# A graph transformer layer: attention and output projection in a bank each, and a new order of residuals, value copies and up chunks

### Which function is being tuned?

```python
def layer(x, adj_mask):                     # x (64, 128, 256), adj_mask (64, 128, 128)
    nx = layernorm(x) * ln1_g + ln1_b
    q, k, v = nx @ Wq + bq, nx @ Wk + bk, nx @ Wv + bv      # split into 8 heads of 32
    scores = einsum('bqhd,bkhd->bhqk', q, k) / sqrt(32)
    scores = where(adj_mask[:, None], scores, -1e9)
    out = einsum('bhqk,bkhd->bqhd', softmax(scores), v).reshape(B, S, H)
    x = x + out @ Wo + bo
    nx = layernorm(x) * ln2_g + ln2_b
    return x + gelu(nx @ W1 + b1) @ W2 + b2
```

### Which lines change?

Output projection writes bank 6 (WO) and attention keeps bank 7. The down products change places between banks 6 and 7, and the first q product goes from bank 6 to bank 1. On TensorE the first attention of a pass comes after one up chunk and its projection two chunks later; each later attention comes right behind the projection before it. On ScalarE the values 0 and 1 are copied before the exponentials. On VectorE the first oT_lo comes ahead of the statistics of the next group, the first residual ahead of their reciprocal root, and one transpose moves behind the third output of the MLP. GpSimd splits its h_lo work after one chunk and not after two.

```diff
@@ -39,10 +39,12 @@
 
 
 ATT = 7
+WO = 6
+FF_BIAS = 6
 XT = 0
 X2T = 0
-DOWN_BANKS = (6, 7, 6, 7)
-QK_BANKS = (6, 2, 3, 0)
+DOWN_BANKS = (7, 6, 7, 6)
+QK_BANKS = (1, 2, 3, 0)
 V_BANKS = (1, 0, 1, 0)
 BIAS = 4
 SCORES = 2
@@ -298,17 +300,19 @@
                 for b in products:
                     n, c = divmod(b, KC)
                     cols = slice(c * P, (c + 1) * P)
-                    if m is not None and b == 0:
-                        wait(pe, y_ok, Y_START + m * G - 1)
+                    if b == 0:
+                        wait(pe, xT_lo_ok, i * KC + KC)
                     if m is not None and b in (1, 2):
                         wait(pe, h_ok, m * FC + 4 + b)
                     split_mm(ps[:, QK_BANKS[b], :],
                              [(w_hi[:, n, k, cols], w_lo[:, n, k, cols], xT_hi[:, k, :], xT_lo[:, k, :])
-                              for k in range(KC)], lambda: wait(pe, xT_lo_ok, i * KC + KC)).then_inc(pe_qk, 1)
+                              for k in range(KC)]).then_inc(pe_qk, 1)
 
             def values(i, graphs):
 
                 for j in graphs:
+                    if j == 0:
+                        wait(pe, qk_ok, i * 4 + 1)
                     if j == 1:
                         wait(pe, qk_ok, i * 4 + 4)
                     if j >= 2:
@@ -337,9 +341,7 @@
 
             def attend(i, j):
 
-                if j > 0:
-                    wait(pe, x2_ok, i * G + j)
-                else:
+                if j == 0:
                     wait(pe, v_ok, i * 3 + 3)
                     wait(pe, v3_ok, i + 1)
                 wait(pe, pT_in[j], i * 16 + 16)
@@ -354,7 +356,9 @@
 
                 wait(pe, oT_hi_ok, i * G + (j + 1))
                 wait(pe, oT_lo_ok, i * G + (j + 1))
-                split_mm(ps[:, ATT, 0:H], [(oT_hi[:, k, :], oT_lo[:, k, :], w_hi[:, 3, k, :], w_lo[:, 3, k, :])
+                if j > 0:
+                    wait(pe, x2_ok, i * G + j)
+                split_mm(ps[:, WO, 0:H], [(oT_hi[:, k, :], oT_lo[:, k, :], w_hi[:, 3, k, :], w_lo[:, 3, k, :])
                                            for k in range(KC)]).then_inc(pe_wo, 1)
 
             def mlp_transpose(m):
@@ -409,7 +413,7 @@
                 pe.wait_ge(vec2_in, 16 * 3)
                 for f in range(FC):
                     for k in range(KC):
-                        last = pe.matmul(ps[:, DOWN_BANKS[0], f:f + 1], stage_b[:, k, f * P:(f + 1) * P], b2c[:, k:k + 1],
+                        last = pe.matmul(ps[:, FF_BIAS, f:f + 1], stage_b[:, k, f * P:(f + 1) * P], b2c[:, k:k + 1],
                                          start=(k == 0), stop=(k == KC - 1))
                 last.then_inc(ff_mm, 1)
 
@@ -424,23 +428,24 @@
 
             def up_and_attend(i, m, with_next):
                 mlp_up(m, 0)
+                wait(pe, y_ok, Y_START + m * G - 1)
+                attend(i, 0)
                 mlp_up(m, 1)
+                mlp_up(m, 2)
                 wait(pe, y_ok, Y_START + m * G)
-                attend(i, 0)
-                mlp_up(m, 2)
                 project(i, 0)
+                attend(i, 1)
                 mlp_up(m, 3)
-                attend(i, 1)
                 mlp_up(m, 4)
                 project(i, 1)
+                attend(i, 2)
                 mlp_up(m, 5)
-                attend(i, 2)
+                if with_next:
+                    transpose_x(i + 1)
                 mlp_up(m, 6)
                 project(i, 2)
-                if with_next:
-                    transpose_x(i + 1)
+                attend(i, 3)
                 mlp_up(m, 7)
-                attend(i, 3)
 
             def cycle(i):
                 m = i - 1
@@ -483,8 +488,8 @@
                 i, m = NG - 1, NG - 2
                 wait(pe, max_ok, i * G * KC + G * KC)
                 up_and_attend(i, m, False)
+                project(i, 3)
                 mlp_down(m, 0)
-                project(i, 3)
                 wait(pe, x2_ok, i * G + G)
                 mlp_down(m, 1)
                 mlp_down(m, 2)
@@ -566,12 +571,12 @@
                 act.copy(h_hi[:, f, :], h_f32[:, f, :]).then_inc(h_hi_ok, 1)
 
             def softmax(i):
+                value(i, 0)
+                value(i, 1)
                 exps(i, 0, 0)
-                value(i, 0)
+                value(i, 2)
                 exps(i, 0, 1)
-                value(i, 1)
                 exps(i, 1, 0)
-                value(i, 2)
                 exps(i, 1, 1)
                 for j in (2, 3):
                     for c in range(KC):
@@ -582,23 +587,23 @@
                 gelu(m, 0)
                 hidden_hi(m, 0)
                 gelu(m, 1)
+                hidden_hi(m, 1)
                 attn_hi(i, 1)
-                hidden_hi(m, 1)
                 gelu(m, 2)
                 hidden_hi(m, 2)
                 gelu(m, 3)
                 hidden_hi(m, 3)
+                attn_hi(i, 2)
                 gelu(m, 4)
-                attn_hi(i, 2)
                 hidden_hi(m, 4)
                 gelu(m, 5)
+                if with_next:
+                    copy_T(i + 1, xT_hi, XT, pe_xT, xT_hi_ok)
                 hidden_hi(m, 5)
                 gelu(m, 6)
-                if with_next:
-                    copy_T(i + 1, xT_hi, XT, pe_xT, xT_hi_ok)
+                attn_hi(i, 3)
                 hidden_hi(m, 6)
                 gelu(m, 7)
-                attn_hi(i, 3)
                 hidden_hi(m, 7)
 
             def cycle(i):
@@ -744,7 +749,7 @@
                 if j == 0:
                     wait(dve, x2_hat_a_ok, i * 2)
                     wait(dve, x2_res_ok, i * G)
-                dve.tensor_tensor(x2[:, j, :], ps[:, ATT, 0:H], x_res[:, j, :], ALU.add).then_inc(x2_ok, 1)
+                dve.tensor_tensor(x2[:, j, :], ps[:, WO, 0:H], x_res[:, j, :], ALU.add).then_inc(x2_ok, 1)
                 wait(dve, x2_ok, i * G + (j + 1))
                 stats(1, i, j, x2)
 
@@ -805,9 +810,8 @@
                 prob_squares(i, 1)
                 inverse(i, 2, 1)
 
-            def softmax_end(i):
+            def last_inverses(i):
                 inverse(i, 3, 0)
-                prob_squares(i, 2)
                 inverse(i, 3, 1)
 
             def attention_end(i):
@@ -817,23 +821,24 @@
             def cycle(i):
                 m = i - 1
                 prob_squares(i, 3)
+                attn_lo(i, 0)
                 for j in range(G):
                     ln1_stats(i + 1, j)
-                attn_lo(i, 0)
-                rsqrt(0, i + 1)
                 residual(i, 0)
                 attn_lo(i, 1)
+                rsqrt(0, i + 1)
                 residual(i, 1)
                 attn_lo(i, 2)
+                lo_T(i + 1, xT_lo, xT_hi, XT, xT_hi_ok, xT_lo_ok)
                 residual(i, 2)
-                lo_T(i + 1, xT_lo, xT_hi, XT, xT_hi_ok, xT_lo_ok)
                 attn_lo(i, 3)
                 residual(i, 3)
                 attention_end(i)
                 softmax(i + 1, m)
+                last_inverses(i + 1)
                 lo_T(i, x2T_lo, x2T_hi, X2T, x2T_hi_ok, x2T_lo_ok)
                 end(m, 2)
-                softmax_end(i + 1)
+                prob_squares(i + 1, 2)
                 end(m, 3)
 
             def first_cycle():
@@ -842,9 +847,10 @@
                 rsqrt(0, 1)
                 prob_squares(0, 1)
                 inverse(0, 2, 1)
-                softmax_end(0)
+                last_inverses(0)
+                prob_squares(0, 2)
                 dve.wait_ge(ff_mm, 1)
-                dve.tensor_tensor(ff_bias[:, :], ps[:, DOWN_BANKS[0], 0:FC], bff[:, :], ALU.add).then_inc(ff_bias_ready, 1)
+                dve.tensor_tensor(ff_bias[:, :], ps[:, FF_BIAS, 0:FC], bff[:, :], ALU.add).then_inc(ff_bias_ready, 1)
                 lo_T(1, xT_lo, xT_hi, XT, xT_hi_ok, xT_lo_ok)
                 prob_squares(0, 3)
                 for j in range(G):
@@ -852,19 +858,18 @@
                     residual(0, j)
                 attention_end(0)
                 softmax(1, None)
+                last_inverses(1)
                 lo_T(0, x2T_lo, x2T_hi, X2T, x2T_hi_ok, x2T_lo_ok)
-                softmax_end(1)
+                prob_squares(1, 2)
 
             def last_cycle():
                 i, m = NG - 1, NG - 2
                 prob_squares(i, 3)
                 for j in range(G):
                     attn_lo(i, j)
-                    if j < 3:
-                        residual(i, j)
+                    residual(i, j)
+                attention_end(i)
                 finish(m, 0)
-                residual(i, 3)
-                attention_end(i)
                 finish(m, 1)
                 finish(m, 2)
                 lo_T(i, x2T_lo, x2T_hi, X2T, x2T_hi_ok, x2T_lo_ok)
@@ -981,9 +986,9 @@
                 m = i - 1
                 for j in range(G):
                     add_b2(m, j)
-                hidden_lo(m, range(2))
+                hidden_lo(m, range(1))
                 ln1(i + 1)
-                hidden_lo(m, range(2, FC))
+                hidden_lo(m, range(1, FC))
```

### What did one profiled run look like?

The page is one execution under the profiler, slowest core; times in us unless marked ns, Lnnn a source line. Parts: engine busy times, 40 slices in busy tenths (PEclk is TensorE's granted clock), DMA queues, the critical chain, the costliest instruction groups (busy, mean ns, idle before and its releaser), DMA issues.

```text
span 874.2 us, 19635 instructions
## 1 busy us (share of the span) xinstructions
PE 747.1 (85%) x5820; PEld 635.5 (73%) x5820; DVE 472.9 (54%) x2147; ACT 509.4 (58%) x1560; POOL 456.3 (52%) x508
## 2 busy tenths in 40 slices
PE   4647588888899888888988888899888889888988
PEld 4545478677687867777786877878677787867787
DVE  4553655647565565647455564645556464554530
ACT  3431666555756756574666657466655746665623
POOL 2340664644746464564737356473735646373644
PEclk9757698989999999999999898998989899898999
DMA  8044341615335161624424162442516244250610
GB/s 234 2 121 124 80 142 49 204 39 158 109 102 153 42 197 39 189 78 132 135 77 151 40 197 68 132 135 67 161 39 194 73 132 135 59 169 12 188 53 25
DMA packets 86546, 96.99 MB, mean 111 GB/s; under 512 B 18432, under 2 KB 78080, under 8 KB 86528
## 3 DMA queue, kind: packets, MB, share of 16 engines
q1 hardware_dynamic: 83440, 96.63, 36.9%
q10 hardware_dynamic: 3088, 0.14, 0.3%
HBM read 54.80 MB, written 41.94 MB: 111 GB/s over the span
## 4 chain that ended last, share of the span: by engine, by line
PE 52%; DVE 14%; DMA 11%; ACT 8%; issue 7%; SPq 6%; POOL 1%; DVEq 1%; ACTq 0%; POOLq 0%
PE ps L278 32%; DMA blocks_dram<-prob_blocks 10%; ACT prob L548 5%; SPq L208 5%; DVE prob L715 4%; PE ps L334 4%; PE ps L349 4%; PE ps L380 3%; PE ps L382 3%; PE ps L381 3%; DVE st L662 3%; DVE prob_blocks L732 2%; PE ps L285 2%; ACT kT L536 1%; ACT v_sb L542 1%
## 5 line engine op out<-in xcount | busy, mean ns | idle before, releaser
L548 ACT ACTIVATE prob<-prob,row_min 128x128 f32<-128x128 f32 x512 | 198.7, 391 | 100.6 <-DVE row_min L715 100.6
L962 POOL TENSOR_TENSOR prob<-prob,inv_sum 128x512 f32<-128x512 f32 x128 | 133.2, 1042 | 213.3 <-DVE inv_sum L723 208.9
L973 POOL TENSOR_TENSOR h_lo<-prob,h_hi 128x512 fp32r<-128x512 f32 x128 | 162.3, 1296 | 92.3 <-ACT h_hi L566 91.6
L380 PE MATMUL ps<-w_hi,h_hi 128*128 128x256 f32 x512 | 156.0, 305 | 0.5 <-DVE x L747 0.5
L382 PE MATMUL ps<-w_hi,h_lo 128*128 128x256 f32 x512 | 152.5, 298 | 0.1
L381 PE MATMUL ps<-w_lo,h_hi 128*128 128x256 f32 x512 | 152.5, 298 | 0.0
L715 DVE CUSTOM_DVE_ANT_0 prob<-ps,mask 128x128 f32<-128x128 f32 x512 | 112.2, 284 | 47.6 <-PE ps L334 47.6
L278 PE MATMUL ps<-x2T_hi,w_hi 128*128 128x512 f32 x256 | 112.3, 438 | 6.7 <-ACT x2T_hi L530 6.7
L554 ACT CAST oT_hi<-ps 128x256 fp32r<-128x256 f32 x64 | 23.9, 373 | 149.9 <-PE ps L349 149.9
L380 PEld LDWEIGHTS ps<-w_hi,h_hi 128*128 128x128 f32 x512 | 106.9, 209 | 2.7 <-DVE x L747 0.7
L381 PEld LDWEIGHTS ps<-w_lo,h_hi 128*128 128x128 f32 x512 | 106.0, 207 | 0.0
(11 more groups left out here) (85 smaller groups left out, 1511.0 us busy)
## 6 DMA issues: line engine op xcount, KB each, us to landing
blocks_dram<-prob_blocks SPq DMA_DIRECT2D x256, 128.0 KB, 3.0
pT<-blocks_dram SPq DMA_DIRECT2D x64, 512.0 KB, 3.8
x_in<-in_x SPq DMA_DIRECT2D x16, 512.0 KB, 3.7
x_res<-in_x SPq DMA_DIRECT2D x32, 256.0 KB, 3.5
out<-y_out SPq DMA_DIRECT2D x64, 128.0 KB, 3.6
pT<-in_L_gnn_W SPq DMA_DIRECT2D x2, 1024.0 KB, 10.1
adj_in<-in_adj SPq DMA_DIRECT2D x16, 64.0 KB, 3.3
stage_a<-in_L_gnn_Wq SPq DMA_DIRECT2D x1, 256.0 KB, 5.5
```

Source lines behind the costliest of these rows:

```text
L380: pe.matmul(ps[:, bank, 0:H], h_hi[:, f, rows], w2_hi[:, f, :], start=(f == 0), stop=False)
L548: last = act.activation(prob[:, j, h, :], prob[:, j, h, :], ACT.Exp, bias=row_min[:, j, h:h + 1], scale=-1.0, accum_out=row_sum[:, j, h:h ...
L962: nc.gpsimd.tensor_tensor(prob[:, j, hs, :], prob[:, j, hs, :], inv_sum[:, j, hs].unsqueeze(2).broadcast_to([P, R, S]), ALU.mult).then_inc ...
L973: nc.gpsimd.tensor_tensor(h_lo[:, f, :], h_f32[:, f, :], h_hi[:, f, :], ALU.subtract).then_inc(h_lo_ok, 1)
```

### How fast was the old version?

| | |
|---|---|
| time, median of 3 runs | 878.05 us (866.03 to 880.48) |
| the profiled execution: its time, its span | 875.98 us, 874.2 us |
| busy: PE, DVE, ACT, POOL | 747.1, 472.9, 509.4, 456.3 us |
| one loop pass, 393.9 to 444.7 us: length, PE busy, granted clock | 50.8 us, 45.1 us, 0.93 |
| 410.9 to 417.5 us (first projection): PE busy, granted clock | 4.26 us, 0.74 |
| 437.0 to 445.5 us (values): PE busy, granted clock | 5.87 us, 0.80 |
| stores of blocks, 128 KB: count, median from issue to landing | 256, 3.0 us |
| loads of pT, 512 KB: count, median from issue to landing | 64, 3.8 us |

### Did it help?

The changed kernel takes 804.73 us (median of 4 runs, 803.32 to 806.3), against 873.47 us of the kernel before on the same chip (4 runs, 866.03 to 880.48). A pass of the loop, taken between the issues of x_in eleven passes apart, went from (685.93 - 128.57) / 11 = 50.67 us to (629.01 - 123.67) / 11 = 45.94 us, 4.73 us less. These two executions took 875.98 and 805.26 us, and 14 such passes give 66 of the 70.7 us between them. The experiments' passes are measured in the same way.

A forecast was written before the change was run, and what follows sets the result against it. TensorE was taken as the bound, 45.1 of 50.8 us a pass being matmuls. Removing 8.8 us and adding 3.1 and 1.3 gave 4.4 us a pass, 66 us of 878 over the passes: 812 us, range 782 to 848.

The forecast's parts named there:

- two waits and the clock around them: TensorE idles before the first output projection and before value products 3 and 4; with lower clock around both, 8.8 us a pass.
- the clock term: Granted clock of 0.74 and 0.80 in the 6.6 and 8.5 us around TensorE's two idle places costs about 3.4 us.
- The second loss: TensorE idles 2.22 and 0.83 us before value products 3 and 4, for ScalarE's copies behind exponentials; goes nearly whole.
- The first loss: TensorE idles 2.38 us for oT_lo before the first output projection; oT_lo right behind the transpose, 2.6 us sooner, removes it.
- New waits for pT: TensorE waits about 1.4, 1.2 and 0.5 us at attentions 1, 2 and 3 for loads of pT, 3.1 together.
- the 1.3 us for a lower clock behind these waits: Allowance of 1.3 us a pass for slower matmuls after TensorE waits for pT at attentions 1, 2 and 3.
- what the new placement costs: Attentions 1, 2 and 3 ahead of an up chunk: 3.1 us of pT waits and 1.3 of lower clock a pass.
- the sum: Net gain of a loop pass: 8.8 - 3.1 - 1.3 = 4.4 us.
- The case for a slower kernel: Half speed behind each pT wait, about 1.7 us each, plus blocks' store and load: near 890 us; over 2% slower 0.03.

### Why was the prediction right in its sum, and where a step missed?

The main cause of the measured outcome (873.47 us before the change and 804.73 after on the same chip, ratio 0.924) is the order of ScalarE: the values are copied out of PSUM ahead of the exponentials, so that TensorE no longer waits for a bank and no longer runs at a low clock behind that wait. With this order alone the kernel took 815.34 us (ratio 0.932); with everything but this order 863.64 us (0.987). The forecast was 812 us. In us a pass: 50.67 before, 46.78 with the copies alone, 44.57 with VectorE's new order as well, and 45.94 with the whole change.

- "TensorE bounds the kernel, and loses 8.8 us a pass to two waits and the clock around them." The two waits are gone, and the clock term was nearly right: 3.4 us were counted, and as many matmuls of a pass are busy 45.05 us before and 41.95 after, 3.1 less.
- "The second loss, for the value copies, goes nearly whole", 4.7 us a pass. Alone the copies took 3.9 us off a pass of 50.7, since the wait for oT_lo grew (45.8 us over the span in place of 35.6, up to 3.3 us each) and kept the clock low there (0.81 over 9 us).
- "The first loss goes", 4.1 us. It goes through VectorE's order: with oT_lo ahead of the statistics and the reciprocal root later, and nothing else, the wait fell from 35.6 to 4.2 us over the span, but other waits of TensorE grew (for the residual of the graph before from 4.3 to 16.7, for pT from 3.3 to 8.9, for the value copies from 47.7 to 51.8), and the kernel took 843.75 us (0.963), 2.2 us a pass. The prediction named the two up chunks between attention and projection beside it. They are not needed: the two orders together, with one bank and one chunk, took 787.97 us (0.901).
- "New waits for pT, 1.4, 1.2 and 0.5 us." One pass has 1.24, 1.44 and 0.28 us, 2.96 for 3.1, and 0.66 more at attention 0, which was not foreseen.
- The term that was wrong is the 1.3 us for a lower clock behind these waits: the granted clock stayed at 1.00 over the 14.5 us with three of them.
- The step that missed is what the new placement costs, 4.4 us a pass by the prediction's terms (3.1 and 1.3). Put onto the two orders it cost 1.4 us a pass (44.57 to 45.94), and 1.3 where the copies stood as before (48.46 to 49.79). And it is paid elsewhere than at the waits. With three attentions each one up chunk later the kernel took 788.2 us (0.899), a pass 1.2 us shorter. The four loads of pT kept their pace, about 17.0 us from first to last, though the wait of attention 1 was gone; the stretch from the last load to the first of the next pass fell from 29.05 to 27.75 us, since the work between the last attention and the k products had shrunk from 7.82 to 6.43 us, by the one up chunk that now stood ahead of it. The changed kernel's pass is bounded by the serial turns of the probabilities and what follows the last of them, and no longer by TensorE alone, which the prediction had as the bound throughout.
- So the sum held (4.4 us a pass forecast, 4.73 measured) in part by luck, because two errors offset: the two orders give 6.1 us and not 8.8, and the placement takes back 1.4 and not 4.4.
- The case for a slower kernel, near 890 us, asked for half speed behind each wait for pT. The clock did not fall behind the waits of 0.28 to 1.44 us.

The Trainium skill, page Perfetto Trace Analysis, section Matmul Optimizations, says that the matmul engine "dynamically scales power based on utilization", so that matmuls should run back to back. The trace agrees: 3.1 of the 4.6 us between the two passes shown are matmuls at a higher granted clock, not idle time. The same page, section Matmuls, advises that independent groups of matmuls rotate through different PSUM banks, so that the copy out of one overlaps the next. Here a bank each for attention and projection, together with the second up chunk, brought nothing: 788.2 us with both (and the last up chunk ahead of the last attention), 787.97 us with neither. The wait that the second bank removes is about 0.6 us twice a pass, and in both kernels the four loads of the turned probabilities take about 17 us from first to last.

What stays open: the second bank and the second up chunk were not run apart from each other, and the moved transpose and the split of h_lo on GpSimd were not run alone. Their joint effect is nothing, by the equal times of the kernels with all of them (788.2 us) and with none (787.97), but one can hide a cost of another.

### What carries over to other kernels?

A short copy that frees a PSUM bank belongs ahead of a long queue of exponentials on the same engine; look at what stands in front of the instruction that a wait names, and count the clock around the wait as well as the wait. When two engines' orders and a placement change at once, ask of each part what it does alone: here two reordered queues gave 0.901, and the rest of the change took it back to 0.924. Where a serial chain of transfers sets the pass, the waits of an engine for it are what the chain leaves over; look for the stretch of the chain that can be shortened, and have no work behind its last step that could have stood ahead of it (1.3 us a pass here).

### What did the runs show of the hardware?

The granted clock did not answer alike to all waits. Around idle times of 2.38 us (0.74 over 6.6 us), of 2.22 us with a second wait soon after (0.80 over 8.5 us, 0.81 over 9 us) and of 3.20 us (0.81 over 9 us) it fell toward the lower level, 1.2 GHz. Around idle times of 1.24, 1.44 and 0.28 us, with busy TensorE between them, it was 1.00 over 14.5 us. A wait for pT is no exception: behind the changed kernel's one long one, 2.61 us near its end, the clock was 0.67 over the 3 us from 757.00 and 0.82 over the next 4.

The low clock falls on the matmuls behind the gap, and not on the gap. In the kernel before it was 1.00 in the idle stretch from 436.50 to 438.80 us, and 0.50, the lower level, from 442.50 to 444.50, where TensorE was busy throughout.

The kernel before also varied with its clock: of its runs on one chip one took 870.49 us at a mean granted clock of 0.916, another 880.46 us at 0.893. The changed kernel's four runs lie within 3 us, at 0.966 to 0.970.

The transfers kept their pace though the core moved more bytes in a second: over the loop 113 GB/s before and 125 GB/s after, and the loads of pT took 3.8 us to land in both.
